# Key weights, initial values and means moved between VectorE, ScalarE and GpSimd in a linear-attention and expert kernel

## What was changed

The second exponential of the keys becomes the product of the first one with `ebonus`, on GpSimd. For that the first one must survive, so the scan of the weights writes to three slots in `stage1`, the buffer that later takes expert weights, and the sum of the denominator reads them there. The initial values are copied by ScalarE and not by VectorE; the product of VectorE waits for that copy. The negative mean of the second norm is formed on GpSimd; ScalarE's square takes the sum itself, with scale -512, and the logarithm's scale becomes 1/512^3.

```diff
--- before.py
+++ after.py
@@ -110,7 +110,6 @@
         half = sb("half", [P, CT], F32)
         shift = sb("shift", [P, CT], F32)
         minus_c = sb("minus_c", [P, CT], F32)
-        u_minus_c = sb("u_minus_c", [P, CT], F32)
         ebonus = sb("ebonus", [P, CT], F32)
         mask = sb("mask", [P, RB * SEG], F32)
         decay = sb("decay", [P, CT, RB * SEG], F32)
@@ -182,6 +181,7 @@
         vn = arena_v[:, :].rearrange("p (n c) -> p n c", c=C)
         ek = arena_t[:, 0:TU].rearrange("p (k n) -> p k n", k=CT)
         s1, eav, sv = [arena_t[:, TU + i * TP:TU + (i + 1) * TP].rearrange("p (k n) -> p k n", k=CT) for i in range(3)]
+        sums = stage1[:, :, :].rearrange("p k f -> p (k f)")[:, 0:3 * RB * SEG].rearrange("p (a n) -> p a n", a=3)
         x2n = arena_s[:, 0:2 * C].rearrange("p (a c) -> p a c", a=2)
         junk = arena_s[:, 2 * C:3 * C]
 
@@ -257,6 +257,7 @@
         k1_ready = sem("k1_ready")
         keys_ready = sem("keys_ready")
         v_used = sem("v_used")
+        v0_ready = sem("v0_ready")
         sv_ready = sem("sv_ready")
         s1_ready = sem("s1_ready")
         num_done = sem("num_done")
@@ -502,12 +503,21 @@
             def padded(buf, j):
                 return buf[:, j, :].rearrange("p (b n) -> p b n", n=SEG)
 
+            def bonus_keys(u):
+
+                j = u % CT
+                pool.wait_ge(k1_ready, u + 1)
+                if u == 0:
+                    pool.wait_ge(c_bonus, 5)
+                nc.gpsimd.tensor_scalar(rows_of(ek, j), padded(s1, j)[:, :, 1:SEG], ebonus[:, j:j + 1], None,
+                                        ALU.mult).then_inc(keys_ready, 1)
+
             def denominator(u):
 
                 j = u % CT
                 pool.wait_ge(keys_ready, u + 1)
                 pool.wait_ge(s1_ready, u + 1)
-                nc.gpsimd.tensor_tensor(rows_of(ek, j), rows_of(ek, j), padded(s1, j)[:, :, 0:T],
+                nc.gpsimd.tensor_tensor(rows_of(ek, j), rows_of(ek, j), padded(sums, u % 3)[:, :, 0:T],
                                         ALU.add).then_inc(den_done, 1)
 
             def ratio(u):
@@ -520,6 +530,9 @@
                                         ALU.mult).then_inc(y_done, 1)
 
             def second_norm(t):
+                pool.wait_ge(x1_ready, t + 1)
+                nc.gpsimd.tensor_scalar(nm[:, t:t + 1], sm[:, t:t + 1], -1.0 / C, None, ALU.mult).then_inc(nm_ready, 1)
+                pool.wait_ge(nm_ready, t + 1)
                 pool.wait_ge(rs2_ready, t + 1)
                 wait(pool, x2T_ready, t - 1)
                 nc.gpsimd.tensor_scalar(x2n[:, t % 2, :], xa[:, t, :], nm[:, t:t + 1], rs2[:, t:t + 1],
@@ -560,6 +573,8 @@
                 nc.gpsimd.tensor_tensor(out, plus, minus, op).then_inc(xf_ready, 1)
 
             for s in range(STEPS):
+                if at(s, LAG_STATES) is not None:
+                    bonus_keys(at(s, LAG_STATES))
                 if at(s, LAG_RATIO) is not None:
                     ratio(at(s, LAG_RATIO))
                 if at(s, LAG_NORM) is not None:
@@ -626,16 +641,24 @@
                 nc.scalar.activation(s1[:, j, :].rearrange("p (b n) -> p b n", n=SEG)[:, :, 1:SEG],
                                      psK[j % 2].rearrange("p (b n) -> p b n", n=T), ACT.Exp,
                                      bias=minus_c[:, j:j + 1]).then_inc(k1_ready, 1)
-                nc.scalar.activation(ek[:, j, :], psK[j % 2], ACT.Exp, bias=u_minus_c[:, j:j + 1]).then_inc(keys_ready, 1)
+
+            def starting_state(u):
+
+                j = u % CT
+                act.wait_ge(vT_ready, u + 1)
+                wait(act, num_done, u - CT + 1)
+                nc.scalar.activation(sv[:, j, :].rearrange("p (b n) -> p b n", n=SEG)[:, :, 0],
+                                     psV[j % 2].rearrange("p (b n) -> p b n", n=T)[:, :, 0],
+                                     ACT.Copy).then_inc(v0_ready, 1)
 
             def variance_and_inverse(t, u):
 
 
                 if t is not None:
-                    act.wait_ge(nm_ready, t + 1)
+                    act.wait_ge(x1_ready, t + 1)
                     wait(act, sq_done, t)
-                    nc.scalar.activation(junk, xa[:, t, :], ACT.Square,
-                                         bias=nm[:, t:t + 1], accum_out=ssq[:, t:t + 1]).then_inc(sq_done, 1)
+                    nc.scalar.activation(junk, xa[:, t, :], ACT.Square, scale=-float(C),
+                                         bias=sm[:, t:t + 1], accum_out=ssq[:, t:t + 1]).then_inc(sq_done, 1)
                 if t is not None and t > TILES - 6:
                     high(t - (LAG_HIGH - LAG_RESIDUAL))
                 if u is not None:
@@ -645,7 +668,7 @@
                 if t is not None:
                     act.wait_ge(sq_done, t + 1)
                     nc.scalar.activation(lnv2[:, t:t + 1], ssq[:, t:t + 1], ACT.Ln,
-                                         bias=eps[:, 0:1], scale=1.0 / C).then_inc(lnv2_done, 1)
+                                         bias=eps[:, 0:1], scale=1.0 / C ** 3).then_inc(lnv2_done, 1)
                 if u is not None:
                     act.wait_ge(lnd_done, u + 1)
                     nc.scalar.activation(den, den, ACT.Exp, scale=-1.0).then_inc(r_ready, 1)
@@ -681,7 +704,7 @@
                                  ACT.Copy).then_inc(c_g3, 1)
             nc.scalar.activation(b1T[:, :, :].rearrange("p e f -> p (e f)"), psM[:, 128:256],
                                  ACT.Copy).then_inc(c_ready, 1)
-            act.wait_ge(c_bonus, 5)
+            act.wait_ge(c_bonus, 4)
             nc.scalar.activation(ebonus[:, :], bonus[:, :], ACT.Exp).then_inc(c_bonus, 1)
             first_rstd(1)
             for s in range(STEPS):
@@ -692,6 +715,8 @@
                     keys(at(s, 0))
                 if at(s, LAG_LOW) is not None and at(s, LAG_LOW) < ACT_LOWS:
                     low(at(s, LAG_LOW))
+                if at(s, 0) is not None:
+                    starting_state(at(s, 0))
                 g, j = s // GB + 1, s % GB
                 if g < NG:
                     first_norm(g * GB + j)
@@ -893,25 +918,18 @@
             def padded(buf, j):
                 return buf[:, j, :].rearrange("p (b n) -> p b n", n=SEG)
 
-            def starting_state(u):
+            def terms(u):
 
                 j = u % CT
-                dve.wait_ge(vT_ready, u + 1)
                 dve.wait_ge(k1_ready, u + 1)
-                nc.vector.tensor_copy(padded(sv, j)[:, :, 0],
-                                      psV[j % 2].rearrange("p (b n) -> p b n", n=T)[:, :, 0]).then_inc(v_used, 1)
-
-            def terms(u):
-
-                j = u % CT
-                dve.wait_ge(v_used, 2 * u + 1)
+                dve.wait_ge(v0_ready, u + 1)
                 product = psV[j % 2].rearrange("p (b n) -> p b n", n=T)
                 nc.vector.tensor_tensor(product, padded(s1, j)[:, :, 1:SEG], product, ALU.mult).then_inc(v_used, 1)
 
             def states(u):
 
                 j = u % CT
-                dve.wait_ge(v_used, 2 * u + 2)
+                dve.wait_ge(v_used, u + 1)
                 if u < CT:
                     dve.wait_ge(c_decay, u + 1)
                 product = psV[j % 2].rearrange("p (b n) -> p b n", n=T)
@@ -920,11 +938,12 @@
                                                  decay[:, j, b * SEG + 1:(b + 1) * SEG],
                                                  psV[j % 2][:, b * T:(b + 1) * T], 0.0,
                                                  ALU.mult, ALU.add).then_inc(sv_ready, 1)
-                nc.vector.tensor_tensor_scan(s1[:, j, :], decay[:, j, :], s1[:, j, :], 0.0,
+                wait(dve, den_done, u - 2)
+                nc.vector.tensor_tensor_scan(sums[:, u % 3, :], decay[:, j, :], s1[:, j, :], 0.0,
                                              ALU.mult, ALU.add).then_inc(s1_ready, 1)
                 dve.wait_ge(sv_ready, RB * (u + 1))
                 if u == 0:
-                    dve.wait_ge(c_bonus, 6)
+                    dve.wait_ge(c_bonus, 5)
 
                 nc.vector.scalar_tensor_tensor(padded(eav, j)[:, :, 1:SEG], product,
                                                ebonus[:, j:j + 1], padded(sv, j)[:, :, 0:T],
@@ -935,10 +954,6 @@
                 dve.wait_ge(yT_ready, t + 1)
                 nc.vector.scalar_tensor_tensor(xa[:, t, :], y_bank(t), 1.0, xa[:, t, :], ALU.mult, ALU.add,
                                                accum_out=sm[:, t:t + 1]).then_inc(x1_ready, 1)
-
-            def minus_second_mean(t):
-                dve.wait_ge(x1_ready, t + 1)
-                nc.vector.tensor_scalar(nm[:, t:t + 1], sm[:, t:t + 1], -1.0 / C, None, ALU.mult).then_inc(nm_ready, 1)
 
             def low(t):
                 dve.wait_ge(xh_ready, t + 1)
@@ -962,7 +977,6 @@
             nc.vector.scalar_tensor_tensor(shift[:, :], bonus[:, :], -C_MAX, half[:, :], ALU.add, ALU.max).then_inc(c_bonus, 1)
             dve.wait_ge(c_bonus, 3)
```

(16 more changed lines are left out.)

## The program it belongs to

```python
def _wkv(time_decay, time_first, k, v):      # k = layernorm(x), v = the context
    w = -exp(time_decay); u = time_first
    for kt, vt in time:                      # aa, bb start at 0, pp at -1e38
        ww = u + kt
        q = maximum(pp, ww)
        e1, e2 = exp(pp - q), exp(ww - q)
        y_t = (e1 * aa + e2 * vt) / (e1 * bb + e2)
        ww2 = pp + w
        q2 = maximum(ww2, kt)
        e1b, e2b = exp(ww2 - q2), exp(kt - q2)
        aa, bb, pp = e1b * aa + e2b * vt, e1b * bb + e2b, q2

x = x + wkv(layernorm(x), context)
h = layernorm(x)
logits = h @ gate_w.T;  sel = top_2(logits.sum(0));  rw = softmax(logits[:, sel])
x = x + sum_k rw[k] * (gelu(h @ w1[sel[k]] + b1[sel[k]]) @ w2[sel[k]] + b2[sel[k]])
```

## The kernel as it stood

| | |
|---|---|
| measured time, median of 3 | 753.27 us (752.98 to 753.62) |
| profiled execution, own time | 752.92 us |
| span of the profile | 751.1 us |
| TensorE busy | 697.7 us, 93% |
| VectorE busy | 493.9 us, 66% |
| ScalarE busy | 387.0 us, 52% |
| GpSimd busy | 106.6 us, 14% |
| chain that ended last | TensorE 85%, VectorE 10%, issue 2% |

### One profiled run, no edit

How to read it: one execution, slowest core, us unless ns; L and a number is a source line. 1 busy time by engine, 2 the same in 40 slices (tenths; PEclk the granted TensorE clock), 3 DMA queues, 4 the chain that set the end, 5 groups by cost and what they waited for, 6 DMA issues and landing times.

```text
span 751.1 us, 9814 instructions
## 1 busy us (share of the span) xinstructions
PE 697.7 (93%) x3386; PEld 337.5 (45%) x3386; DVE 493.9 (66%) x827; ACT 387.0 (52%) x633; POOL 106.6 (14%) x113
## 2 busy tenths in 40 slices
PE   3365679999999999999999999999999999999998
PEld 3254454444444444444444444444444444444443
DVE  6999877997756765576556655765566566444443
ACT  5679757565446543654365446443654456443430
POOL 6456760202000200020002000200011000000000
PEclk9989679999999999999999999999999999999999
DMA  9300015101100300030003000300011000000112
GB/s 329 123 2 1 0 36 162 57 0 57 57 1 0 113 1 0 2 113 0 1 1 113 0 1 1 112 0 0 0 65 46 0 0 0 1 1 0 57 71 98
DMA packets 17108, 30.44 MB, mean 41 GB/s; under 512 B 800, under 2 KB 2984, under 8 KB 17072
## 3 DMA queue, kind: packets, MB, share of 16 engines
q1 hardware_dynamic: 16896, 29.89, 11.4%
q10 hardware_dynamic: 176, 0.09, 0.0%
HBM read 25.78 MB, written 4.19 MB: 40 GB/s over the span
## 4 chain that ended last, share of the span: by engine, by line
PE 85%; DVE 10%; issue 2%; DMA 1%; ACT 1%; POOL 0%; SPq 0%; DVEq 0%; POOLq 0%
PE ps L1576 15%; PE ps L1574 15%; PE ps L1575 15%; PE ps L1600 11%; PE ps L1604 11%; PE ps L1602 11%; DVE arena_t L919 3%; DVE arena_t L929 2%; PE ps L1515 1%; PE ps L1517 1%; PE ps L1516 1%; DVE ps L909 1%; DMA xa<-in_x_dram 1%; DVE bn L882 1%; DVE xa L936 1%
## 5 line engine op out<-in xcount | busy, mean ns | idle before, releaser
L1574 PE MATMUL ps<-arena_y,arena_v 128*128 128x512 f16 x512 | 194.2, 379 | 0.0
L1576 PE MATMUL ps<-arena_y,arena_v 128*128 128x512 f16 x512 | 194.2, 379 | 0.0
L1575 PE MATMUL ps<-arena_y,arena_v 128*128 128x512 f16 x512 | 194.1, 379 | 0.0
L1300 DVE SCALAR_TENSOR_TENSOR arena_v<-arena_t,scale,arena_v 128x512 f16<-128x512 f32 x112 | 86.4, 771 | 118.1 <-ACT arena_v L823 118.1
L1249 DVE SCALAR_TENSOR_TENSOR xa<-ps,rwd,xa 128x512 f32<-128x512 f32 x128 | 95.7, 748 | 66.3 <-PE ps L1576 65.8
L819 ACT ACTIVATE arena_t<-arena_t,bias,gsc 128x512 f32<-128x512 f32 x84 | 67.8, 808 | 100.7 <-DVE arena_t L1336 53.3
L823 ACT ACTIVATE arena_v<-arena_t,scale 128x512 f16<-128x512 f32 x112 | 80.8, 722 | 5.1
L1574 PEld LDWEIGHTS ps<-arena_y,arena_v 128*128 128x128 f16 x512 | 50.1, 98 | 60.8 <-DVE arena_v L1215 0.3
L1576 PEld LDWEIGHTS ps<-arena_y,arena_v 128*128 128x128 f16 x512 | 50.0, 98 | 60.5
L1575 PEld LDWEIGHTS ps<-arena_y,arena_v 128*128 128x128 f16 x512 | 50.0, 98 | 60.3
L578 POOL TENSOR_TENSOR arena_s<-stage 128x512 f32<-128x512 f32 x7 | 8.9, 1269 | 371.8 <-DMA stage<-in_L_ffn_w_dram 340.7
(11 more groups left out here) (220 smaller groups left out, 1126.5 us busy)
## 6 DMA issues: line engine op xcount, KB each, us to landing
stage<-in_L_ffn_w_dram SPq DMA_DIRECT2D x15, 1024.0 KB, 5.0
arena_v<-in_ctx_dram SPq DMA_DIRECT2D x4, 1024.0 KB, 13.8
out_dram<-xa SPq DMA_DIRECT2D x16, 256.0 KB, 2.0
xa<-in_x_dram SPq DMA_DIRECT2D x3, 1024.0 KB, 11.5
xa<-in_x_dram SPq DMA_DIRECT2D x4, 256.0 KB, 3.3
stage<-in_L_ffn_w_dram SPq DMA_DIRECT2D x4, 256.0 KB, 3.6
b2b<-in_L_ffn_b_dram SPq DMA_DIRECT2D x2, 256.0 KB, 7.5
b1rows<-in_L_ffn_b_dram ACTq DMA_DIRECT2D x1, 64.0 KB
```

The lines of the kernel that those rows point to most:

```text
L1300: nc.vector.scalar_tensor_tensor(hl[:, n, f, :], g32[:, slot, :], scale[:, par, HID:HID + 1], hh[:, n, f, :], ALU.mult, ALU.subtract).then ...
L1574: nc.tensor.matmul(psB[t], hid_h, w2h[:, par, f, :], start=(f == 0), stop=False)
L1575: nc.tensor.matmul(psB[t], hid_h, w2l[:, par, f, :], start=False, stop=False)
L1576: last = nc.tensor.matmul(psB[t], hid_l, w2h[:, par, f, :], start=False, stop=(f == FT - 1))
```

## On the chip

The edit cost 1.7% of the run time.

The changed kernel took 766.59 us (median of 6 runs, 764.34 to 767.98), the kernel before 753.44 us beside it. The ratio is 1.0167, with a 95% interval of 1.0154 to 1.0180: 13 us slower, where 2.6 us faster was forecast. The profiled execution took 766.18 us.

A forecast was written before the change was run, and what follows sets the result against it. VectorE was taken to bound the scan stage, up to about 90 us. Removing two small instructions, 9 x 0.20 and 7 x 0.12 us, saves 2.6 us: 753.3 less 2.6 is 750.7 us, range 749.0 to 753.2.

The forecast's parts named there:

- What bounds the stage: Scan stage up to about 90 us: VectorE bounds it, busy 29.79 of 30.00 us between 60 and 90 us.
- The size of the product: New product on GpSimd: should cost what its multiply of the same size costs, 0.77 us.
- The reserve of GpSimd: GpSimd before its denominator sum: 1.7 us idle a step, of which 0.92 is used and 0.8 stays.
- The gain on VectorE: VectorE's scan steps: copy and mean removed save 9 x 0.20 and 7 x 0.12 us, 2.6 us in all.
- The mean on GpSimd after 90 us: After 90 us: the mean costs on GpSimd about what the squares gain by not waiting for it, nothing net.
- The rival: Scan stage: GpSimd with added waits lags, or ScalarE delivers late; half a microsecond in nine steps, 755.5 us; slower: 0.10.

## Review

### Why the prediction was wrong

**The main cause.** The product that GpSimd got made the kernel 12 us slower: with the product alone put back as an exponential on ScalarE it took 754.4 us against 766.6. It made GpSimd, and not VectorE, the engine that sets the scan stage. GpSimd was busy 29.47 of 30 us between 60 and 90 us, and a step from one denominator to the next grew from 4.65 to 5.58 us over the nine late steps.

**What bounds the stage: right before, wrong after.** VectorE set the step before, busy 29.79 of 30 us. The prediction kept that bound and counted what leaves VectorE. After the change VectorE was busy 23.11 of the same 30 us, and GpSimd set the step.

**The size of the product: wrong.** It was put at 0.77 us, from a multiply of the same size with two operations. With one operation it takes 1.57 us uncontested. The same product with an added "+ 0.0" took 0.70 us, and the kernel 756.7 instead of 766.6 us: this one term is worth 9.9 of the 12.2 us. The kernel before already had the row, its `decay` product, one operation on 514 elements:

```profile
L540 POOL TENSOR_SCALAR decay<-mask,dcol 128x514 f32<-128x514 f32 x4 | 6.2, 1577 | 0.0
```

The operation's form should have chosen the row, and the engine and size did. The Trainium skill, page "GPSIMD Engine Reference", section "3.1 Elementwise — side-by-side cycle accounting", gives 769 ns measured for 512 elements at its best case. The second norm's 768 ns agrees, the one-operation form is twice that, and the product with "+ 0.0", at 697 ns, lies below it; the measured number decides.

**The reserve of GpSimd: wrong, and the deeper error.** The prediction read 19.0 us of idle time before 11 denominators, 1.7 us a step, as room, used 0.92 of it and kept 0.8. But most of that idle time was the wait for the scan of the weights, "key scan", 1.20 us long. The kernel before, in its timeline:

```profile
63.07 0.78 POOL L525 TENSOR_SCALAR arena_s<-xa,nm,rs 128x512 f32<-128x512 f32 x1
...
63.89 1.20 DVE L923 TENSOR_TENSOR_SCAN arena_t<-decay,arena_t 128x514 f32<-128x514 f32 x1
...
65.24 1.18 POOL L510 TENSOR_TENSOR arena_t<-arena_t 128x512 f32<-128x512 f32 x1 [1.39 <-DVE arena_t L923]
```

GpSimd's work that reads SBUF and the scan mostly held each other up in that slot. In the changed kernel a scan that started 0.02 us after GpSimd's ratio took 2.25 us, and a ratio that started in a scan 1.79 for 1.18. With the scan's second input taken from PSUM, in two halves, no instruction of either engine was lengthened (661 ns a half, 221 ns the mean). One instruction is easier on the scan: the one-operation product, when it started first, held it back by 0.12 us at most, with up to 1.1 us of overlap. An estimate from its two rows with a lengthened scan is that it blocks only in its first 0.57 us (21.80 to 22.37 in one of them).

So where GpSimd sets the step, it is GpSimd's sum plus most of the scan. In an early step that is denominator 1.15, product 1.53, ratio 1.2 and scan 1.2, 5.1 us, where the kernel with the scan's input in PSUM took 4.47. In a late one the exclusion-free sum is 4.95 us. With the scan it is 5.82 us where the scan fell behind the ratio, and about 5.5 where the scan began under the product.

The Trainium skill, page "SBUF — State Buffer", section "Who interferes with whom", says that a VectorE instruction with two SBUF inputs contends with a GpSimd instruction that reads SBUF, that the shared ports are an exclusive lock, and that issue order decides who blocks. This case's traces agree in both orders for the ratio (2.25 us of scan, 1.79 us of ratio). They differ for the one-operation product issued first, beside which the scan took 1.20 to 1.32 us in the changed kernel; the measurement decides.

**Shared between the two.** Together they make the loss, and their shares overlap: a short product leaves the scan more of its slot. With the short product the exclusion still cost something: the late steps took 4.98 us against 4.65 before, although GpSimd's own instructions made only 4.05. Without exclusion the early steps would lose nothing and nine late ones 4.95 - 4.65 = 0.3 us each, an estimate of 3 us from those rows. An extra 1.57 us product in the kernel before, which nobody waited for, cost 10.3 us. GpSimd's own instructions made 4.70 us a step there, against late steps of 4.65 before, and the steps took 5.52. How the late steps of the changed kernel split exactly stays open, since the run with the scan's data in PSUM brought a wait of TensorE's of its own and took 763.2 us.

**The gain on VectorE: much smaller.** It was counted as 2.6 us, 0.12 us a step for the copy of the initial values and 0.20 for copy and mean together. With only the initial values moved the kernel took 753.3 us against 753.6. The copy had cost 0.20 us in the steps without a mean (4.46 to 4.26 us), but nothing in those with one, since there it ran while the mean waited for its sum. With both moved, late steps in which nothing collided did shrink by the 0.20 us counted (4.56 to 4.36 us). But with the mean on GpSimd other work fell into the key scan: the second norm took 1064 ns on average for 768, and the nine late steps 42.84 us against 41.87.

**The mean on GpSimd after 90 us: wrong.** It was put at nothing net. The way from the last denominator to the sum of the logits took 19.2 to 19.8 us in the four traces with the mean on GpSimd and 18.4 to 18.6 in the four with it on VectorE. This is the 1.1 us that the changed kernel loses behind the scan stage. In all, the mean on GpSimd cost 1.1 us, 754.4 against 753.3.

**The rival.** "GpSimd no longer keeps up" was named, with 755.5 us and a chance of 0.10. The direction was right and the price (2.2 us over the time before) six times too small. It gave half a microsecond to each of nine steps. They lost 0.93 each, and the way from the first scan to the first of them took another 1.8 us.

### What to carry to other kernels

Before work goes to GpSimd, lay its instructions of one step and VectorE's instructions with two SBUF inputs end to end, as if they ran on one engine. If that sum exceeds the step, expect the stage to slow. The sum is only a rough estimate. In three kernels here it was 5.25, 5.90 and 6.12 us, and the late steps took 4.98, 5.52 and 5.58. With the product back on ScalarE and the mean on GpSimd it was 4.55, and single collisions still made the late steps 4.76 us on average. Idle time of GpSimd that ends with such a VectorE instruction is mostly that instruction's slot and not room. Take a duration from a row with the same engine, size and number of operations, and read an instruction that grows without being edited as a sign of exclusion, because its blocked time is listed as busy.

### What the hardware showed that was not expected

- On GpSimd a multiply of 128x512 fp32 by a scalar per partition took 1566 to 1570 ns with one operation and 697 with a second one added, from the same rows of 257 elements.
- VectorE's scan of 514 elements, both inputs in SBUF, took 1.20 us beside an idle GpSimd and up to 2.25 when it started behind GpSimd's ratio; GpSimd's one-column mean took 0.22 us, and 1.13 when it fell into the scan. The scan of 256 with its data in PSUM stayed at 661 to 674 ns in all these traces.
- The same scan took only 1.20 to 1.32 us when it started under the one-operation product, though that product reads SBUF, with up to 1.1 us of overlap. The product took 2.49 and 2.58 us when the scan was first.
- Filling GpSimd with instructions that read nothing (three fills, 1.46 us a step) still cost 7.9 us, and what they held back read SBUF during the scan: the second norm took 1281 ns for 768, the scan 1626 for 1203. A fill itself ran for 0.49 us beside a scan, and neither was lengthened.
